# Layer 1's output: two of four banks added by VectorE with a running sum, their squares summed by ScalarE, and one joined record for the aggregation

**Profiler page.** How to read it: one execution, slowest core, us unless ns; L and a number is a source line. 1 busy time by engine, 2 the same in 40 slices (tenths; PEclk the granted TensorE clock), 3 DMA queues, 4 the chain that set the end, 5 groups by cost and what they waited for, 6 DMA issues and landing times. The chain is left out here.

```text
span 8420.9 us, 210816 instructions
## 1 busy us (share of the span) xinstructions
PE 7655.7 (91%) x65872; PEld 4001.3 (48%) x65872; DVE 7156.1 (85%) x15691; ACT 5682.9 (67%) x9634; POOL 3289.4 (39%) x2964
## 2 busy tenths in 40 slices
PE   3789998899989999899989999899998899988999
PEld 2543456434563345633456334563355533555334
DVE  7779897798878988799877998779987799887984
ACT  3659747696467964679546895468945599455982
POOL 5414453144432444324433344423444244541430
PEclk6889999899999999899998999999999899998999
DMA  7100161002610035100451005410053100630002
GB/s 193 58 27 2 47 168 37 22 2 67 165 38 5 2 86 145 41 2 2 102 130 41 2 2 120 114 39 2 2 139 97 37 2 8 149 85 32 1 6 76
DMA packets 1039417, 483.06 MB, mean 57 GB/s; under 512 B 738944, under 2 KB 1004384, under 8 KB 1028192
## 3 DMA queue, kind: packets, MB, share of 16 engines
q1 hardware_dynamic: 1038432, 470.73, 21.2%
HBM read 295.29 MB, written 175.37 MB: 56 GB/s over the span
## 5 line engine op out<-in xcount | busy, mean ns | idle before, releaser
L768 PE MATMUL PS<-score_hi,R 64*128 64x512 f16 x8192 | 1576.4, 383 | 3.1 <-DVE negsharp L1440 3.0
L1440 DVE CUSTOM_DVE_ANT_0 R<-PS,SCR 128x512 f32<-128x512 f32 x2048 | 1320.6, 685 | 11.4 <-PE PS L768 6.1
L1040 ACT ACTIVATE SCR<-SCR,negsharp 128x512 fp8e4<-128x512 f32 x2048 | 1329.2, 710 | 0.0
L1040 ACT ACTIVATE SCR<-R,negsharp 128x512 fp8e4<-128x512 f32 x2048 | 1328.7, 710 | 0.1
L1440 DVE CUSTOM_DVE_ANT_0 SCR<-PS,SCR 128x512 f32<-128x512 f32 x2048 | 1320.4, 685 | 6.0 <-PE PS L768 3.2
L1588 POOL TENSOR_TENSOR R<-X,tiny 128x1024 f16<-128x1024 f32 x240 | 455.0, 1896 | 2173.7 <-PE PS L768 2173.7
L899 ACT ACTIVATE R<-PS 128x512 f32<-128x512 f32 x512 | 305.9, 598 | 1234.8 <-PE PS L528 1207.7
L494 PE MATMUL PS<-R,conv_hi 128*128 128x512 f16 x3072 | 1017.0, 385 | 48.5 <-POOL R L1539 48.5
L1102 DVE BATCH_NORM_STATS2 bnst<-X 128x6 f32<-128x512 f32 x1536 | 999.6, 685 | 13.7 <-ACT X L862 6.1
L798 PE MATMUL PS<-R,code_hi 128*64 128x512 fp8e4 x4096 | 827.1, 400 | 11.6 <-DVE X L1447 11.0
L768 PEld LDWEIGHTS PS<-score_hi,R 64*128 64x128 f16 x8192 | 397.4, 94 | 865.2 <-DVE negsharp L1440 416.2
(11 more groups left out here) (196 smaller groups left out, 16454.9 us busy)
## 6 DMA issues: line engine op xcount, KB each, us to landing
SCR<-x SPq DMA_DIRECT2D x450, 352.0 KB, 4.5
out<-R SPq DMA_DIRECT2D x256, 512.0 KB, 3.2
R<-mode_halves SPq DMA_DIRECT2D x48, 1024.0 KB, 4.8
row_bands<-SCR SPq DMA_DIRECT2D x120, 256.0 KB, 4.3
R<-row_bands SPq DMA_DIRECT2D x48, 512.0 KB, 6.2
SCR<-mode_halves SPq DMA_DIRECT2D x16, 1024.0 KB, 5.9
R<-x SPq DMA_DIRECT2D x30, 352.0 KB, 4.6
R<-modes SPq DMA_DIRECT2D x8, 1024.0 KB, 8.0
```

Of the source, the lines that this page charges most:

```text
L768: t = pe.matmul(bank(2 * (k % 3) + q), left[c % 2][rows, pix], table[rows, :], start=i == 0, stop=i == 2)
L1040: act.activation(OH[k % 3][t2].bitcast(F8), sharp[(2 * k + t2) % 16], ACT.Exp, bias=negsharp[:, k % 8, t2:t2 + 1], scale=-1.0, saturate=Fa ...
L1440: dve.tensor_tensor_reduce(sharp[(2 * k + t2) % 16], bank(2 * (k % 3) + t2), code_bias, -SHARP, FAR, ALU.add, ALU.min, negsharp[:, k % 8, ...
```

**Timings so far.**

| | us |
|---|---|
| median of 3 runs | 8434.53 (8419.6 to 8437.65) |
| the profiled execution | 8422.69 |
| its span | 8420.9 |

**Computes.**

```python
def _L1_conv_ref(x, weights_real, weights_imag):
    xc = jnp.transpose(x, (0, 3, 1, 2))
    x_ft = jnp.fft.rfft2(xc, norm='ortho')
    Wc = (weights_real + 1j * weights_imag).astype(jnp.complex64)
    out_modes = jnp.einsum('bixy,ioxy->boxy', x_ft[:, :, :modes, :modes], Wc)
    out_ft = out_ft.at[:, :, :modes, :modes].set(out_modes)
    y = jnp.fft.irfft2(out_ft, s=(h, w), norm='ortho')
    return jnp.transpose(y, (0, 2, 3, 1))

def _gn(v, G=32, eps=1e-5):
    g = v.reshape(B_, H_, W_, G, C_ // G)
    m = jnp.mean(g, axis=(1, 2, 4), keepdims=True)
    s = jnp.var(g, axis=(1, 2, 4), keepdims=True)
    return ((g - m) / jnp.sqrt(s + eps)).reshape(v.shape)

x = x + _L0_conv_ref(_gn(x), ...)   # wavelet convolution, dense residual, gelu
x = x + _L1_conv_ref(_gn(x), ...)   # 16 x 16 Fourier modes: the output of this layer is what the change touches
x = x + _L2_conv_ref(_gn(x), ...)   # nearest of 512 codes; its _gn needs mean and variance of the x above
x = x + _L3_conv_ref(_gn(x), ...)   # 3 x 3 convolution
```

**Modification.** For z = 2 the identity matmul and ScalarE's copy go, and VectorE adds the bank to `X` as it does for z = 3. Both of VectorE's additions also leave a sum over their 512 columns. ScalarE squares the two new pieces of `X` less the mean of layer 1's input (`shift`), into the bank that was just read, and leaves the sum of the squares. VectorE's BN statistics stay for z = 0 and 1 alone. Behind the loop six small operations and a memset join the 32 sums and 32 sums of squares into one record of count, mean and squared deviations, and the aggregation reads 195 columns of records for 384.

```diff
--- before.py
+++ after.py
@@ -72,6 +72,8 @@
         conv_hi = sb("conv_hi", [P, 6, P], F16)
         conv_lo = sb("conv_lo", [P, 6, P], F16)
         bnst = sb("bnst", [P, 64 * 6])
+        moved = sb("moved", [P, 8])
+        shift, total, power, mean_off, off_square = (moved[:, i:i + 1] for i in range(5))
         agg = sb("agg", [P, 2])
         tiny = sb("tiny", [P, 12])
         negsharp = sb("negsharp", [P, 8, 2])
@@ -137,6 +139,8 @@
         OT = SCR[0:96, 0:1024].bitcast(F16).rearrange("p (o s y) -> p o s y", s=2, y=MODES)
         idw = SCR[:, 1024:1280].bitcast(F16)
         idy = SCR[:, 1280:1408]
+
+        sums_x2, sums_sq = SCR[:, 1920:1952], SCR[:, 1952:1984]
         WM = R1[:, 0:2048].rearrange("p (n o) -> p n o", o=C)
         W16 = R1[:, 4096:6144].bitcast(F16).rearrange("p (n s o) -> p n s o", s=2, o=C)
 
@@ -236,6 +240,8 @@
         s_yp = sem("layer1_output_ready")
         s_x2 = sem("x2_written")
         s_x2a = sem("x2_copied")
+        s_x2q = sem("x2_squares_summed")
+        s_x2s = sem("x2_sums_joined")
         s_iy = sem("scaled_identity_ready")
         s_xh = sem("x_high_ready")
         s_xn = sem("x_normalised")
@@ -718,10 +724,10 @@
                 def layer1_rows(m):
 
                     if m >= 2:
-                        pe.wait_ge(s_x2, b * 16 + m - 1)
-                        pe.wait_ge(s_x2a, b * 48 + 3 * (m - 1))
+                        pe.wait_ge(s_x2, (b * 16 + m - 1) * 2)
+                        pe.wait_ge(s_x2q, (b * 16 + m - 1) * 2)
                         past(pe)
-                    for z in range(3):
+                    for z in range(2):
                         at = (z * 16 + m) * 512
                         pe.matmul(bank(4 * (m % 2) + z), idy, X[:, at:at + 512], start=True, stop=False,
                                   skip_group_check=True)
@@ -731,7 +737,7 @@
                             for z in range(4):
                                 part = slice(32 * z, 32 * z + 32)
                                 t = pe.matmul(bank(4 * (m % 2) + z)[:, i * 256:(i + 1) * 256], left[part, r:r + 2, :],
-                                              idw[part, right * 256:(right + 1) * 256], start=term == 0 and z == 3, stop=term == 2,
+                                              idw[part, right * 256:(right + 1) * 256], start=term == 0 and z >= 2, stop=term == 2,
                                               skip_group_check=True)
                     t.then_inc(s_yp, 1)
 
@@ -1023,10 +1029,16 @@
                     act.activation(ZH[:, :, 8 * g:8 * g + 8], block_in(g), ACT.Copy).then_inc(s_zc, 1)
                 for m in range(16):
                     act.wait_ge(s_yp, b * 16 + m + 1)
-                    for z in range(3):
+                    for z in range(2):
                         at = (z * 16 + m) * 512
                         act.activation(X[:, at:at + 512], bank(4 * (m % 2) + z), ACT.Copy,
                                        scale=1.0 / YSCALE).then_inc(s_x2a, 1)
+                    for z in (2, 3):
+                        at, i = (z * 16 + m) * 512, 2 * m + z - 2
+                        act.wait_ge(s_x2, (b * 16 + m) * 2 + z - 1)
+                        past(act)
+                        act.activation(bank(4 * (m % 2) + z), X[:, at:at + 512], ACT.Square, bias=shift,
+                                       accum_out=sums_sq[:, i:i + 1]).then_inc(s_x2q, 1)
                 barrier(act, b, 4)
 
                 stats(2)
@@ -1230,9 +1242,9 @@
                 dve.scalar_tensor_tensor(nb, mg, -1.0, rs, ALU.mult, ALU.mult).then_inc(s_st, 1)
                 dve.wait_ge(s_st, base + 12)
 
-            def stats(b, layer):
-
-                dve.bn_aggr(agg[:], bnst[:]).then_inc(s_st, 1)
+            def stats(b, layer, measured=384):
+
+                dve.bn_aggr(agg[:], bnst[:, 0:measured]).then_inc(s_st, 1)
                 spread(b, layer)
                 scale_and_shift(b, layer)
 
@@ -1359,6 +1371,7 @@
                 barrier(dve, b, 2)
 
                 stats(b, 1)
+                dve.tensor_scalar(shift, mg, -1.0, None, ALU.mult)
 
                 def store_image_dft(half):
                     dve.wait_ge(s_fg, 2 + b * 8 + 4 * half + 4)
@@ -1406,18 +1419,32 @@
 
                 for m in range(16):
                     dve.wait_ge(s_yp, b * 16 + m + 1)
-                    at = (48 + m) * 512
-                    dve.scalar_tensor_tensor(X[:, at:at + 512], bank(4 * (m % 2) + 3), 1.0 / YSCALE, X[:, at:at + 512],
-                                             ALU.mult, ALU.add).then_inc(s_x2, 1)
-                    for z in range(3):
-                        dve.wait_ge(s_x2a, b * 48 + 3 * m + z + 1)
+                    for z in (2, 3):
+                        at, i = (z * 16 + m) * 512, 2 * m + z - 2
+                        dve.scalar_tensor_tensor(X[:, at:at + 512], bank(4 * (m % 2) + z), 1.0 / YSCALE, X[:, at:at + 512],
+                                                 ALU.mult, ALU.add, accum_out=sums_x2[:, i:i + 1]).then_inc(s_x2, 1)
+                    for z in range(2):
+                        dve.wait_ge(s_x2a, b * 32 + 2 * m + z + 1)
                         measure(X[:, (z * 16 + m) * 512:(z * 16 + m + 1) * 512], (z * 16 + m) * 6)
-                    dve.wait_ge(s_x2, b * 16 + m + 1)
-                    measure(X[:, at:at + 512], (48 + m) * 6)
+                count = 32.0 * 512
+                dve.wait_ge(s_x2, b * 32 + 32)
+                dve.tensor_reduce(total, sums_x2, AX.X, ALU.add).then_inc(s_x2s, 1)
+                dve.wait_ge(s_x2s, b * 5 + 1)
+                dve.tensor_scalar(bnst[:, 193:194], total, 1.0 / count, None, ALU.mult).then_inc(s_x2s, 1)
+                dve.wait_ge(s_x2s, b * 5 + 2)
+                dve.tensor_tensor(mean_off, bnst[:, 193:194], shift, ALU.add).then_inc(s_x2s, 1)
+                dve.wait_ge(s_x2s, b * 5 + 3)
+                dve.scalar_tensor_tensor(off_square, mean_off, -count, mean_off, ALU.mult, ALU.mult).then_inc(s_x2s, 1)
+                dve.wait_ge(s_x2q, b * 32 + 32)
+                dve.tensor_reduce(power, sums_sq, AX.X, ALU.add).then_inc(s_x2s, 1)
+                dve.wait_ge(s_x2s, b * 5 + 5)
+                past(dve)
+                dve.tensor_tensor(bnst[:, 194:195], power, off_square, ALU.add)
+                dve.memset(bnst[:, 192:193], count)
                 barrier(dve, b, 4)
 
 
-                stats(b, 2)
+                stats(b, 2, 195)
 
                 dve.tensor_copy(shift_rows[0:C, :], wide(nb[0:C, :], P)).then_inc(s_bias, 1)
                 dve.tensor_copy(shift_rows[C:P, :], wide(nbh[C:P, :], P)).then_inc(s_bias, 1)
```

**Outcome.** The kernel now needs 1.3% less time.

| | us |
|---|---|
| before, in the runs that stand beside it | 8431.1 (8419.6 to 8437.65) |
| changed | 8320.77 (8303.62 to 8326.51) |
| ratio, 95% interval | 0.9866 (0.9852 to 0.988) |
| the profiled execution | 8326.51 |

The account below looks back on a forecast made before the run. TensorE was taken to bound layer 1's output loop; 0.79 us less a step, 16 times, gives 12.6 us an image, with the work behind the loop nearly cancelling. Eight images save 8 x 12.5 = 100 us: 8334 us, range 8304 to 8376.

Parts of the forecast that it names:

- The limit: Layer 1's output row loop: TensorE sets the pace, a step repeating every 3.54 us without idle time on TensorE.
- What the matmuls are worth: Row loop: one of three fp32 banks leaves TensorE, 2.84/3 = 0.95 us, so TensorE alone would need 2.59 us.
- The allowance for mutual waits: Row loop: three engines nearly level, each freeing what another waits for, so 2.75 us a step was taken.
- the 2.4 to 2.7 us that were allowed: Row loop, ScalarE: four passes at about 2.1 us, with accumulator reads and waits 2.4 to 2.7 us.
- The first step of each image: Row loop: 0.79 us less a step, counted 16 times alike, 12.6 us for an image.
- The chain behind the loop: Seven small VectorE operations add about 1.6 us; aggregation returns about 0.93, the last step 0.62; cancelling within 0.2 us.
- The strongest way to no gain: Row loop: ScalarE's reads and waits bring its step to 3.54 us, plus table loads: about 8455 us; slower had chance 0.04.

Follow-up runs that it names:

- short squares: The changed kernel with ScalarE's squares taken over 64 of the 512 columns of each piece, so layer 2's input variance is wrong: 8313.95 us.

**Why the prediction was right, and which terms were off.**

**The limit was named rightly, and the gain came from both halves of the change.** The forecast said that TensorE paces the loop at layer 1's output, and that a third of its identity matmuls less lets a step, one of the loop's 16 rounds in an image, fall until the three engines are nearly level. The step fell from 3.54 to 2.68 us. This is the main cause of the 110 us: with one longer step in most images the mean is 2.694 us for 3.539, and 0.845 us x 15 steps behind the first x 8 images = 101 us of the 111 us that the loop gave in the traces; the first steps gave the other 10. With the third identity matmul put back and all else as changed, the step was 3.54 us again and the kernel took 8427.8 us, the time of before (8428.7). With the matmul gone but VectorE's statistics left whole, VectorE had six passes, 3.57 us a step, TensorE waited 0.84 us a step for it, and the kernel took 8426.5 us. Before, TensorE had 3.54 us of work in a step and VectorE five passes that filled 3.10 of it. Relief for VectorE alone left TensorE's 3.54 us; the matmul taken from TensorE alone put a sixth pass on VectorE. Only both together gave the 110 us.

**What the matmuls are worth was oversized, and hid behind another error.** An fp32 matmul shows in the trace as two part-matmuls, six in a step before and four after. The forecast divided 2.84 us for the six by three and took 0.95 us for a bank, so 2.59 us for TensorE's step. Measured, the step lost 0.86 us, 0.43 us for each part-matmul. Six of them show as 2.84 us of merged busy time and four as 1.96 us, so some 0.2 us of either is there for any number of them, and a third of 2.84 us counted a part of that as well. TensorE's own step is 2.68 us: with squares over 64 columns for 512, which took 0.32 us for 0.69, it stayed at 2.68 us, with VectorE and ScalarE waiting for TensorE.

**The allowance for mutual waits was not used.** The forecast took 2.75 us for a step, 0.16 us above TensorE's supposed 2.59 us, since the engines would be nearly level. VectorE still waited 0.17 us a step, two passes with sums and two of statistics taking less than the step. ScalarE's two copies and two squares (0.69 us each, with 0.20 us for each read of the accumulator) ended 2.49 us after they began, inside the 2.4 to 2.7 us that were allowed. The two errors, 0.09 us too little for TensorE and 0.16 us for waits that did not come, are of opposite sign: 0.79 us a step were forecast and 0.86 came. That the step came out so near is in part luck.

**The first step of each image was taken as any other.** In seven of eight images before, TensorE ran at least part of the first six part-matmuls at a granted clock of 0.50, its 1.2 GHz level, and they took 4.5 to 5.4 us for 2.84 in the next step. In the changed kernel's first trace the same held for seven images, and the four part-matmuls took 2.7 to 3.8 us for 1.96. So VectorE's first addition began 5.3 to 6.2 us after the loop's first matmul in those images before, and 4.2 to 4.8 us after it in the changed kernel. Summed over all eight images that stretch went from 42.8 to 33.0 us, 1.2 us less an image, where 0.79 us had been counted. A part of this is chance: five images began the loop at 0.50 before and one in this trace, but four did in a second trace of the changed kernel, which has 35.7 us, 0.9 us less an image than before. The Trainium skill (TensorE: Matmul & The Clock Gate, What's actually happening) states that an idle TensorE is throttled to 1.2 GHz and that activity releases it to 2.4 GHz. The traces agree in part. Behind the first matmuls of the loop the granted clock was 1.00 to its end, with TensorE busy for 46.01 of 46.01 us (504.57 to 550.58 us before). But ahead of the loop it stayed at 0.50 from 446 to 466 us in the changed kernel's first image, though the short matmuls there are recorded busy for 19.20 of 20.00 us.

**The chain behind the loop nearly cancelled, as forecast.** Forecast for each image were 1.6 us of small operations against 0.93 us from a shorter aggregation and 0.62 us from one pass less in the last step. Measured, the operations took 1.2 us, from 551.26 to 552.42 us, and the aggregation gave back 0.86 us (1.89 to 1.03). The stretch from the last row matmul to layer 2's first score matmul went from 11.19 to 10.82 us, 0.37 us less an image, 2.9 us in all, where nothing had been counted. The operations were sized at 0.19 to 0.26 us each, and two of them started within 0.11 us of the one before.

**The strongest way to no gain did not come.** It needed over 0.7 us for reading ScalarE's accumulator and its waits, and two more table loads an image. The read took 0.20 us, and no table load came with the square. The table loads that recur stood at 16, 8 and 8 in both traces.

**What stayed outside the sum.** In the first pair of traces the loop gave 111 us and the chain 3 us, yet the spans differ by 96 us. The rest of the kernel was 18 us longer, 16 of them in layer 1's short matmuls ahead of the loop, where TensorE's clock rose later in some images: about 51 us an image at best and near 58 at worst. A second trace of the same changed kernel had 429.6 us there for 440.8 (424.5 before), and a span of 8313.7 us for 8324.7. So most of it is not the change's doing. The medians of the changed kernel's two sets of runs, 8320.8 and 8312.3 us, differ by 8.5 us. The Trainium skill (TensorE: Matmul & The Clock Gate, What's actually happening) says of the number of matmuls that run at 1.2 GHz at a kernel's start that it is "run-variable". The two traces of the changed kernel show such variation in its middle too: in the seventh image this stretch took 57.7 us at a mean granted clock of 0.55 in one, and 51.3 us at 0.67 in the other.

**What to carry to other kernels.**

Where two engines are within a few tenths of a microsecond of each other in a loop's step, as TensorE's 3.54 us and VectorE's 3.1 us here, work moved from one to the other can buy nothing, as it did here; it has to leave both, towards the engine that waits most (ScalarE, 1.96 us a step), and each half of such a change can look worthless if it is timed alone, as both did here. Price a removed instruction by the distance between starts in steady state, not by its share of a merged busy time. And before one trace's total is taken for the change's worth, sum the stretch that it touches apart from the rest: here one pair of traces showed 96 us between the spans and 114 us in the stretch.

**What was not expected of the hardware.**

A sum adds nearly nothing to a VectorE addition: two additions with sums start 1.23 us ahead of what follows them (538.12 to 539.35), two without, in the kernel in which VectorE never waits, 1.19 us (514.96 to 516.15), and the 0.08 us reads of the accumulator lie under the next pass. On ScalarE the read (0.20 us) overlaps the next square too, and the squares start 0.70 us apart (539.09 and 539.79), where plain copies start 0.49 us apart (three in 1.57 us, 0.60 us the last).

In the changed kernel one step of the sixteen, the same in seven of eight images, took 2.82 us for 2.68; with short squares it was gone. The timeline of the first image, where line 1034 is ScalarE's copy, 1040 its square and 732 the identity matmul:

```profile
529.54 0.19 ACT L1040 ACTIVATION_READ_ACCUMULATOR PS<-X,moved 128x1 f32 x1
529.84 1.96 PE L732 MATMUL PS<-X,SCR 128*128 128x512 f32 x4
529.94 1.09 ACT L1034 ACTIVATE X<-PS 128x512 f32<-128x512 f32 x2 [0.20 <-PE PS L739]
...
531.05 0.69 ACT L1040 ACTIVATE PS<-X,moved 128x512 f32<-128x512 f32 x1
...
532.38 0.19 ACT L1040 ACTIVATION_READ_ACCUMULATOR PS<-X,moved 128x1 f32 x1
...
532.66 0.67 PE L732 MATMUL PS<-X,SCR 128*128 128x512 f32 x1
```

TensorE may fill a bank again only when the squares of two steps before have been summed. Here the first square began 1.11 us behind the copies' start (529.94 to 531.05) for 0.97 us in other steps, the last read of the accumulator ended at 532.57 us, and TensorE began its next step 0.09 us later, at 532.66, 2.82 us after the one before. In the usual step that distance is 0.1 us as well (529.73 to 529.84). With short squares the square was late in the same step of the same seven images, but it ended sooner, and the step kept 2.68 us. So ScalarE is level with TensorE in the changed kernel, and a square that is 0.14 us late already costs a longer step; why it is late there stays open.
